# Tail of an attention and feed-forward kernel: read order, float16 up-projections, a reordered last body, residuals on ScalarE

### What does this kernel compute?

```python
x = x + xattn(layernorm(x), ctx, ctx, mask, Wq, Wk, Wv, Wo)   # 32 query heads, 8 kv heads, 128 wide, rope, tanh cap 30
h = layernorm(x)
query = h @ Wq.T                                    # 64 wide
router = (query @ Wr.T) @ (aux_keys @ Wr.T).T / sqrt(48) + log_rel
top = top_k(router, 8)                              # of 128 slots
w = softmax(query . aux_keys[top] / sqrt(64) + log_rel[top])
aux_out = (w @ aux_values[top]) @ Wvd.T @ Wvu.T     # down to 32, up to 512
norm_var = log1p(var(h)) / (mean(log1p(var(h))) + 1e-6)
learned = gelu(h @ Wu1.T + bu1) @ Wu2.T + bu2
u = clip(0.5 * norm_var + 2.5 * sigmoid(learned), 0, 5)
gate = sigmoid(gate_w1 * clip((u - 0.5) / 1.5, 0, 1) + gate_bias); gate = where(gate < 0.05, 0, gate)
x = x + h + gate * aux_out
```

### What does the change do?

- In a `first` body VectorE reads the slot scores out of PSUM between the products and the sum of K's rotation, and no longer after the sum.
- The up-projections take float16 pairs (three matmuls of K = 32) in place of one float32 matmul. The two tiles of a pair are interleaved; for this `Wvu` and the down-projected values are split into a high and a low part.
- In the last body, the third group's normalisation moves from VectorE to ScalarE; its slot weights' transposition and its learned part move from before the last output projection to after it.
- The tail's uncertainty branch for the fourth group is done in two halves of two tiles. Its residual moves from GpSimd to ScalarE, as x * (1 + rstd) - mean * rstd. The up-projections use two pairs of PSUM banks in turn (`out_ps`, `proj_ps`), and the last of them (`early_up(5)`) runs while VectorE finishes the four late tiles. Five small matmuls are added (`HOLD_TAIL`). The store of the last two tiles is issued by ScalarE's queue.

The diff, cut to its core:

```diff
+DOWN_SCALE = 2.0**2
+UP_OUT = 1.0 / (DOWN_SCALE * FFN_SCALE)
...
+        up16 = xT[:, 2 * (at + VB + SLOTS):2 * (at + VB + SLOTS) + 2 * HID]
+        up_raw = spare[NG][:, F_VU - F_STAY:F_VU - F_STAY + HID]
...
-        SHARED = range(0, TILES - 2 * TPG)
-        FINISHED = range(TILES - 2 * TPG, TILES)
+        PAIRS = [(TPG * g + j, TPG * g + j + 2) for g in range(NG - 1) for j in range(2)]
+        SHARED = [t for pair in PAIRS[0:4] for t in pair]
+        FINISHED = [*PAIRS[4], *range(TILES - TPG, TILES), *PAIRS[5]]
...
-        dT = sb("dT", [P, NG, P])
+        dT = sb("dT", [P, 2, NG, P], F16)
...
-            def up_projection(g, pair, banks):
-
-                for i in range(2):
-                    p = 2 * pair + i
-                    rows = slice(p * VB, (p + 1) * VB)
-                    last = nc.tensor.matmul(banks[i][:, :], dT[rows, g, :], up[rows, :], start=True, stop=True)
+            def up_projection(tiles, banks):
+
+                for i, (a, b) in enumerate(PASSES):
+                    for t, bank in zip(tiles, banks):
+                        g, p = divmod(t, TPG)
+                        rows = slice(p * VB, (p + 1) * VB)
+                        last = nc.tensor.matmul(bank[:, :], dT[rows, a, g, :], up16[rows, b * HID:(b + 1) * HID],
+                                                start=i == 0, stop=i == len(PASSES) - 1)
                 return last
...
-            for p in range(3):
+            for p in range(TPG):
                 project_o(n, here, p)
-            transpose_weights(g, proj_ps[0])
-            learned_part(g, score_ps[0])
-            project_o(n, here, 3)
...
-                return late_products(score_ps[0][:, half * PAIR:(half + 1) * PAIR], F_U1, UNC, half, terms)
+                return late_products(score_ps[half][:, 0:PAIR], F_U1, UNC, half, terms)
...
-            def early_up(k):
-
-                if k == 0:
-                    pe.wait_ge(down_ok, NG - 1)
-                elif k <= len(SHARED) // 2:
-                    pe.wait_ge(gated, 2 * k)
-                else:
-                    pe.wait_ge(result, 2 * k - len(SHARED))
-                up_projection(k // 2, k % 2, proj_ps).then_inc(up_ps, 1)
+            def late_learned(half):
+
+                pe.wait_ge(gelu_ok, DONE + half + 1)
+                for i in range(2):
+                    at = half * PAIR + i * P
+                    last = nc.tensor.matmul(score_ps[half][:, i:i + 1], z[:, at:at + P], fw[:, F_U2:F_U2 + 1],
+                                            start=True, stop=True)
+                last.then_inc(learned_ps, 1)
+
+            def early_up(k, banks):
+                up_projection(PAIRS[k], banks).then_inc(up_ps, 1)
+
+            def late_up_projection(half, banks):
+                pe.wait_ge(down_lo, DONE + half + 1)
+                up_projection((TPG * g + 2 * half, TPG * g + 2 * half + 1), banks).then_inc(late_up, 1)
 
             pe.wait_ge(a_lo, 2 * BODIES)
             late_hidden(0, pv_ps)
-            slot_down(g - 1, proj_ps[1])
+            learned_part(g - 1, score_ps[0])
+            transpose_weights(g - 1, proj_ps[0])
             late_query(0, HIGH)
             pe.wait_ge(learned_ok, g)
             late_uncertainty(0, HIGH)
             late_query(0, LOW).then_inc(query_ps, 1)
-            late_uncertainty(0, LOW)
+            late_uncertainty(0, LOW).then_inc(unc_ps, 1)
+            keep_warm(HOLD_TAIL, proj_ps[1])
             pe.wait_ge(lv_ok, 1)
-            pe.wait_ge(down_ok, g)
             nc.tensor.matmul(proj_ps[1][:, 0:1], ones_m[:, :], lvs[:, 0:1], start=True, stop=True).then_inc(mean_ps, 1)
+            late_slots(0)
             pe.wait_ge(o_added, TPG * BODIES)
             late_hidden(1, out_ps)
-            late_slots(0)
+            slot_down(g - 1, proj_ps[0])
             late_query(1, HIGH)
             late_query(1, LOW).then_inc(query_ps, 1)
+            late_slots(1)
             late_uncertainty(1, HIGH)
             late_uncertainty(1, LOW).then_inc(unc_ps, 1)
-            late_slots(1)
+            pe.wait_ge(up_lo, 1)
+            pe.wait_ge(down_lo, NG - 2)
+            early_up(0, out_ps)
             pe.wait_ge(mean_ok, 1)
-            early_up(0)
+            pe.wait_ge(down_lo, NG - 1)
+            early_up(1, proj_ps)
             late_transpose(0)
-            early_up(1)
+            late_learned(0)
             late_down(0)
-            pe.wait_ge(down_ok, BEFORE_ONE + 1)
-            up_projection(g, 0, out_ps).then_inc(late_up, 1)
-            early_up(2)
-            learned_part(g, score_ps[0])
+            pe.wait_ge(gated, 2)
+            early_up(2, out_ps)
             late_transpose(1)
+            late_learned(1)
             late_down(1)
-            early_up(3)
-            pe.wait_ge(down_ok, BEFORE_ONE + 2)
-            up_projection(g, 1, pv_ps).then_inc(late_up, 1)
-            early_up(4)
-            early_up(5)
+            pe.wait_ge(gated, 4)
+            early_up(3, proj_ps)
+            pe.wait_ge(gated, 6)
+            late_up_projection(0, out_ps)
+            late_up_projection(1, pv_ps)
+            pe.wait_ge(gated, 8)
+            early_up(4, proj_ps)
+            pe.wait_ge(result, 2)
+            early_up(5, proj_ps)
...
+            act.wait_ge(h_shift, 1)
+            act.wait_ge(hT_ps, KC * g)
+            act.wait_ge(h_res, g)
+            for p in range(TPG):
+                nc.scalar.activation(xn[:, p, :], x_res[:, TPG * g + p, :], ACT.Identity,
+                                     bias=shift_h[:, p:p + 1], scale=rstd[:, p:p + 1]).then_inc(h_ok, 1)
...
-            weights_copy(g, proj_ps[0])
-            learned_function(g, score_ps[0])
...
+
+            def late_residual(tiles):
+
+                for p in tiles:
+                    t = TPG * g + p
+                    act.wait_ge(h_ok, DONE_TILES + p + 1)
+                    act.wait_ge(h_scale, p // 2 + 1)
+                    nc.scalar.activation(x_res[:, t, :], x_res[:, t, :], ACT.Identity, bias=shift_h[:, p:p + 1],
+                                         scale=scale_h[:, p:p + 1]).then_inc(h_res, 1)
...
             act.wait_ge(early_arg, 1)
             nc.scalar.activation(gate[:, EARLY], gate[:, EARLY], ACT.Tanh, scale=0.5).then_inc(early_tanh, 1)
             late_query_copy(1)
-            uncertainty_copy(g, score_ps[0])
-            uncertainty_square(g)
-            gate_tiles((0, 1))
+            late_residual((1,))
+            late_uncertainty_copy(1)
+            gate_pair(0, out_ps)
             late_slot_function(0)
+            late_gelu_function(0)
             late_weights_copy(0)
-            gelu_function(g)
-            gate_tiles((2, 3))
+            gate_pair(1, proj_ps)
             late_down_copy(0)
+            late_learned_function(0)
+            late_gelu_function(1)
             late_slot_function(1)
             late_weights_copy(1)
-            learned_function(g, score_ps[0])
+            gate_pair(2, out_ps)
             late_down_copy(1)
-            gate_tiles((4, 5))
+            late_learned_function(1)
+            late_residual((2, 3))
             act.wait_ge(gate_arg, 1)
             nc.scalar.activation(gate[:, LATE], gate[:, LATE], ACT.Tanh, scale=0.5).then_inc(gate_tanh, 1)
-            gate_tiles((6, 7))
-            act.wait_ge(result, len(FINISHED))
-            act.dma_start(out[(TILES - 1) * P:TILES * P, :], x_res[:, TILES - 1, :]).then_inc(stored, 16)
+            gate_pair(3, proj_ps)
+            for i in (6, 7):
+                act.wait_ge(result, i + 1)
+                act.dma_start(out[FINISHED[i] * P:(FINISHED[i] + 1) * P, :],
+                              x_res[:, FINISHED[i], :]).then_inc(stored, 16)
...
-            late_residual((0, 1))
...
+                if between is not None:
+                    logits(between, pv_ps)
+                    routing_scores(between, pv_ps)
...
+            def down_low(g, bank):
+                dve.wait_ge(down_ok, g + 1)
+                minus(dT[:, 1, g, :], bank[:, 0:P], DOWN_SCALE, dT[:, 0, g, :]).then_inc(down_lo, 1)
...
+                    if h == QPK - 1 and second is not None:
+                        down_low(second, pv_ps[1])
...
-                            rotate_k(m)
+                            rotate_k(m, first)
                         if first is not None:
-                            logits(first, pv_ps)
-                            routing_scores(first, pv_ps)
...
-                if n == LAST - 1:
-                    open_normalise(NG - 2)
...
+                    dve.wait_ge(up_hi, 1)
+                    minus(up16[:, HID:2 * HID], up_raw, FFN_SCALE, up16[:, 0:HID]).then_inc(up_lo, 1)
...
+            late_routes(0)
             late_hidden_low(1, out_ps)
-            late_choose(0)
-            gelu_argument(g)
-            late_choose(1)
-            gelu(g)
+            late_replace(0)
+            late_keep(0)
+            down_low(g - 1, proj_ps[0])
+            late_routes(1)
 ```

(112 more changed lines are left out.)

100 lines of the change are left out of this document (66 added, 34 removed).

### What did one profiled run look like?

How to read it: one execution, slowest core, us unless ns; L and a number is a source line. 1 busy time by engine, 2 the same in 40 slices (tenths; PEclk the granted TensorE clock), 3 DMA queues, 4 the chain that set the end, 5 groups by cost and what they waited for, 6 DMA issues and landing times.

```text
span 1080.4 us, 18834 instructions
## 1 busy us (share of the span) xinstructions
PE 1045.0 (97%) x7598; PEld 555.2 (51%) x7598; DVE 873.3 (81%) x1300; ACT 383.2 (35%) x685; POOL 463.1 (43%) x389
## 2 busy tenths in 40 slices
PE   8999999999999999999999999999999999999985
PEld 6555555455555555445555555544555545555542
DVE  6999887777888878777777787878878888978783
ACT  4565332233334333223333333223333323332352
POOL 4674534433344443443434444444333453353442
PEclk9999999999999999999999999999999999999995
DMA  9101210111111210111111111012120000000003
GB/s 372 59 22 55 69 36 30 46 45 45 35 45 35 69 45 22 44 45 46 45 35 45 36 44 46 21 45 69 45 81 12 20 21 21 10 12 20 21 13 144
DMA packets 45863, 53.25 MB, mean 49 GB/s; under 512 B 3793, under 2 KB 37201, under 8 KB 45137
## 3 DMA queue, kind: packets, MB, share of 16 engines
q1 hardware_dynamic: 44768, 50.54, 14.3%
q10 hardware_dynamic: 1008, 1.52, 0.4%
HBM read 47.58 MB, written 4.46 MB: 48 GB/s over the span
## 4 chain that ended last, share of the span: by engine, by line
PE 79%; DVE 12%; issue 2%; DMA 2%; ACT 2%; POOL 1%; SPq 0%; ACTq 0%; DVEq 0%
PE proj_ps L386 40%; PE out_ps L386 26%; PE pv_ps L457 4%; PE score_ps L435 4%; DVE rot_s L1431 3%; PE score_ps L443 2%; DVE rot_c L1436 1%; DVE rot_c L1428 1%; DVE attn L1397 1%; PE proj_ps L650 1%; DMA rden<-rden_d 1%; DMA m_u<-mask_t_dram 1%; DMA rden_d<-rden_c 1%; DVE xT L1423 1%; DVE rden_c L1470 1%
## 5 line engine op out<-in xcount | busy, mean ns | idle before, releaser
L386 PE MATMUL out_ps<-w,attn 128*128 128x512 f16 x1536 | 352.2, 379 | 1.0 <-DVE x_res L1490 1.0
L386 PE MATMUL proj_ps<-xT,w 128*128 128x512 f16 x1524 | 350.6, 380 | 2.0 <-DVE rden L1431 1.1
L386 PEld LDWEIGHTS out_ps<-w,attn 128*128 128x128 f16 x1536 | 149.6, 98 | 180.8 <-issue 3.1
L386 PEld LDWEIGHTS proj_ps<-xT,w 128*128 128x128 f16 x1524 | 141.7, 98 | 177.9 <-issue 18.4
L1234 POOL TENSOR_TENSOR qT<-rot_c,qT 128x512 f16<-128x512 f32 x128 | 149.2, 1165 | 144.7 <-ACT qT L908 144.7
L1428 DVE TENSOR_TENSOR rot_c<-proj_ps,cos_q 128x512 f32<-128x512 f32 x128 | 87.8, 686 | 127.6 <-PE proj_ps L386 127.4
L1431 DVE TENSOR_TENSOR rot_s<-proj_ps,sin_q 64x512 f32<-64x512 f32 x256 | 176.1, 688 | 3.4
L1280 POOL TENSOR_TENSOR e<-e,mask 128x512 f32<-128x512 f32 x64 | 81.0, 1290 | 219.3 <-ACT e L1033 219.3
L924 ACT CAST prob<-e 128x512 f16<-128x512 f32 x64 | 39.6, 618 | 339.8 <-POOL e L1285 339.8
L1285 POOL TENSOR_TENSOR e<-e,rden 128x512 f32<-128x512 f32 x64 | 81.0, 1266 | 182.4 <-DMA rden<-rden_d 182.4
L1436 DVE TENSOR_TENSOR rot_c<-rot_c,rot_s 128x512 f32<-128x512 f32 x155 | 140.0, 903 | 5.4
(11 more groups left out here) (241 smaller groups left out, 880.6 us busy)
## 6 DMA issues: line engine op xcount, KB each, us to landing
w_raw<-weights_dram SPq DMA_DIRECT2D x28, 640.0 KB, 4.0
rden<-rden_d SPq DMA_DIRECT2D x128, 128.0 KB, 2.9
out_dram<-x_res SPq DMA_DIRECT2D x15, 256.0 KB, 2.0
x_res<-x_dram SPq DMA_DIRECT2D x3, 1024.0 KB, 18.0
w<-weights_dram SPq DMA_DIRECT2D x2, 640.0 KB, 12.1
cT<-ctx_t_dram SPq DMA_DIRECT2D x4, 256.0 KB, 5.0
x_res<-x_dram ACTq DMA_DIRECT2D x4, 256.0 KB, 5.4
cT<-ctx_t_dram SPq DMA_DIRECT2D x1, 1024.0 KB, 12.8
```

Source lines behind the costliest of these rows:

```text
L386: last = nc.tensor.matmul(out_ap, a, b, start=i == 0, stop=i == len(terms) - 1)
```

### How fast was the old version?

| what | value |
|---|---|
| time of the profiled execution, us | 1082.21 |
| its span, us | 1080.4 |
| TensorE busy | 1045.0 us, 97% |
| VectorE busy | 873.3 us, 81% |
| ScalarE busy | 383.2 us, 35% |
| GpSimd busy | 463.1 us, 43% |
| chain that ended last, by engine | PE 79%, DVE 12%, issue 2%, DMA 2%, ACT 2%, POOL 1% |
| PE busy, granted clock, 1040 to 1050 us | 7.47 us, 1.00 |
| PE busy, granted clock, 1050 to 1060 us | 7.75 us, 0.50 |
| PE busy, granted clock, 1060 to 1070 us | 7.81 us, 0.50 |
| PE busy, granted clock, 1070 to 1081 us | 2.08 us, 0.50 |

### Faster or slower?

The kernel now needs 0.82% less time.

| | before | after |
|---|---|---|
| median, us | 1083.57 (1081.15 to 1084.5, 4 runs) | 1073.97 (1073.62 to 1075.68, 4 runs) |
| span of the profiled execution, us | 1080.4 | 1071.8 |
| TensorE busy, us | 1045.0 | 1038.8 |

The ratio is 0.9918 with a 95% interval of 0.9898 to 0.9938: the kernel is 0.8% faster, 9.6 us in the medians, 8.6 us in the two profiled spans.

The account below looks back on a forecast made before the run. TensorE was taken to bound the kernel up to the last body, then short chains through VectorE and ScalarE from about 1036 us. Terms 3 + 1 + 1 + 3.5 + 1 = 9.5 us off 1084.05 gave 1074.5 us, range 1068 to 1081.

Parts of the forecast that it names:

- The slot reads inside K's rotation: In two bodies TensorE lost 3.4 us waiting for VectorE's slot reads; reading inside K's rotation removes about 3 us.
- The last body: In the last body the transposition and learned part no longer precede the last output projection: about 1 us off.
- The fourth group's residual on ScalarE: In the tail, VectorE's normalisation took 2.57 us beside GpSimd's residual; with the residual on ScalarE about 1 us back.
- The last pair of up-projections behind the late tiles: At the end, placing it there hides the wait for VectorE and the matmul: 3 to 4 us, summed as 3.5.
- Halving the uncertainty and two pairs of banks: In the tail, ScalarE's gated pairs come 2 to 4 us earlier, less four residuals of about 0.65 us; summed as 1.
- The float16 pairs: Up-projections: three passes per pair take 1.4 us if tiles overlap, 2.8 if not, against 2.08; nothing counted.
- the way to the other side: Float16 pairs do not overlap, ScalarE's residuals delay gated pairs: tail grows 8 us against 4 saved in bodies, 1088 us.

### Why was the prediction right in its sum and where its terms were off?

The changed kernel took 1073.97 us against 1083.57 us (ratio 0.9918, interval 0.9898 to 0.9938); forecast were 1074.5 us and a range of 1068 to 1081. The sum was 9.5 us, and 9.6 us came off, but that they meet is in good part luck. The slot reads (3 us) and the last pair of up-projections (3.5 us) were put much too high, the last body (1 us) and the tail between (1 us) too low, and the crowding of the last stores was missing.

**The main cause.** No single edit makes the time. The gain is mainly waits taken out of the last 80 us, where TensorE no longer sets the pace: by the traces' milestones 2.8 us in the last body, 3.6 us in the tail between the second half's slot matmuls (`late_slots(1)` in the diff) and the operations on VectorE that finish the last eight tiles, 2.35 us in the finishing, and 1.5 us in the bodies before, less 0.3 us lost ahead of those slot matmuls and 1.35 us lost in the stores, 8.6 us in all. The largest of these steps is the 3.6 us, and the one cause in it that an experiment shows is the order of TensorE's queue. Before, the transposition of the second half's slot weights had its operands at 1056.2 us and began at 1060.92 us, since two up-projections and the learned part, 5.4 us of matmuls at half clock, stood ahead of it in the queue. ScalarE sat idle 5.42 us for it, and its gated pairs, which stood behind in its own queue, waited too. With this order changed alone in the kernel before, ScalarE's idle time fell to 1.87 us and the kernel took 1.4 us less (interval 0.1 to 2.7 us; about 2.6 us by the traces, after 0.93 us is set aside that came from a later fall of the clock). The Trainium skill (TensorE: Matmul & The Clock Gate, section "Step-by-step: what each phase is for") says that matmuls stay in program order while weight loads may be pulled ahead. The trace agrees: the transposition began 4.7 us after its operands were ready.

**The slot reads inside K's rotation** were put at 3 us, nearly the whole wait of 3.4 us that TensorE had for them. The term was three times too large. Moving a read ahead in VectorE's queue moves the rest of that queue back: TensorE's wait for VectorE's low part of the attention rose from 1.6 to 3.7 us in the same stretch. With the reads alone put back, those bodies took 1.0 us more. The wait was real, but two thirds of it were only passed on.

**The last body**, where two small products moved behind the last output projection, was put at 1 us. It gave 2.8 us up to the first transposition of the tail. With the old order alone put back, 1.35 us of them went, and half of that was regained later in the tail, so this step's net worth is 0.7 us by the traces and 1.8 us by the ratios. The other 1.43 us lie where ScalarE took over the third group's normalisation; the prediction had no term for that, and it was not run alone.

**The fourth group's residual on ScalarE** was put at 1 us. The mechanism was seen: VectorE's normalisation of two tiles fell from 2.57 us beside GpSimd's residual to 0.99 us without it. But the time from the tail's first transposition to the second half's slot matmuls did not get shorter (11.24 us before, 11.56 after). With the two products put back from there into the last body it took 10.87 us: 0.7 us went to them, and at most 0.4 us of gain is left for the residual and everything else in this stretch.

**The last pair of up-projections behind the late tiles** was put at 3 to 4 us: TensorE's wait of 1.62 us plus the matmul's 2.08 us. But VectorE worked during the wait, on the pair before. What could be hidden was VectorE's own idle time, 2.25 us in the kernel before:

```profile
1073.73 1.41 DVE L1835 SCALAR_TENSOR_TENSOR x_res<-proj_ps,gate,x_res 128x512 f32<-128x512 f32 x2 [2.25 <-PE proj_ps L650]
```

The finishing operations did get shorter by about that, 7.71 to 5.36 us, 2.35 us. The second thing that failed is that nothing was said of what comes after them: five stores issued in 2.1 us landed in 2.9 to 3.6 us in place of 2.0 to 2.2, with the DMA engines busy without a gap at 378 GB/s, and the time from the last operation to the end rose from 2.62 to 3.97 us. With the old order alone put back, finishing took 1.72 us longer and the stores 1.42 us less, so its net worth was about 0.3 us by the trace; the medians (ratio 0.9936 against 0.9918) allow more.

**Halving the uncertainty and two pairs of banks** were put at 2 to 4 us, less four residuals on ScalarE of 0.65 us each, and counted as 1 us; the middle of that is 0.4 us, and the residuals took 0.75 to 0.81 us each. This stretch gave 3.6 us, but the early first half isn't the reason. With the first half's GELU and learned part held back to stand beside the second's, the kernel took as long (ratio 0.992 against 0.9918), and in its trace this stretch was 1.9 us shorter. The order in which the tail's matmuls stand was shown to gain, in the kernel before. How much the two pairs of banks gained was not run alone, and neither were the five small matmuls that were added ahead of the slot matmuls: in the changed kernel the clock fell 6.5 us after the second half's slot matmuls, in the kernel before 3.3 us after them, and what part of the 3.6 us is due to that stays open.

**The float16 pairs** were counted as nothing, and that was too little credit for the single product: a pair took 1.46 us at half clock against 2.08 in float32, and 0.84 us (1045.27 to 1046.11) against 1.13 at full clock. The forecast of 1.4 us for a pair whose two tiles overlap held. Here are the first two of its three passes at full clock; the second tile's matmuls start 0.02 us after the first tile's, and both tiles begin a new pass after 0.22 us:

```profile
1045.27 0.39 PE L666 MATMUL out_ps<-xT,dT 32*128 32x512 f16 x2
1045.29 0.39 PE L666 MATMUL proj_ps<-xT,dT 32*128 32x512 f16 x2
1045.49 0.38 PE L666 MATMUL out_ps<-xT,dT 32*128 32x512 f16 x2
1045.51 0.38 PE L666 MATMUL proj_ps<-xT,dT 32*128 32x512 f16 x2
```

With float32 alone put back, the kernel took 0.4 us more by the trace and 1.8 us by the ratios; how much of the gain is due to it stays open between these.

So the way to the other side, that ScalarE's longer queue would cost more than all gains, did not come: ScalarE is busy 390.5 us against 383.2, but its gated pairs came earlier, since it waited less.

### What carries over to other kernels?

When several engines pass small products around, look for an engine that sits idle before an instruction whose operands are long ready: look then at what stands ahead in the queue of the engine named; moving a line there may be enough. A wait removed by moving work ahead in a full queue should be counted only after the next product of that queue has been looked at; here a third of it was left. When a wait of one engine looks worth hiding, count the idle time of the engine that sets the end, not the wait of the other. Follow a tail to the landing of the last store: shortening the last operations can crowd the stores and give back most of what was won.

### What did the runs show of the hardware that was not expected?

- The fall of the granted clock in the tail has no fixed place: counted from the second half's slot matmuls it came 3.3 us later in the kernel before and 5.5 us later in nearly the same program. TensorE was busy 0.98 us of the 2 us before the fall in the one; in the other it was idle for one of these 2 us and busy 0.99 us of the next. Between these two tails the clock made 0.93 us of difference. In four traces of the changed kernel and its variants the fall came 6.5 to 8.2 us after the same point, and the time from there to the first finishing operation was 19.68 or 19.69 us in all four. With the float32 pairs put back into the changed kernel the clock was at 0.98 again from 1061 to 1064 us and at 0.59 in the 3 us after that.
- Five float32 stores of 256 KB, issued within 2.1 us over two queues, landed in 2.9 to 3.6 us, with the DMA engines full (share 1.02, 378 GB/s) for the 5 us from 1066 us on; with the old order of finishing, which leaves the DMA engines a pause, the stores from 1066 us on landed in 2.0 to 2.2 us.
- VectorE's TENSOR_SCALAR over two tiles of 128x512 float32 took 2.57 us while GpSimd worked on float32 tiles of that size and 0.99 us without it, in the same trace and in the changed kernel's.
